# Attention: the transpose of a tile's maxima behind the transposes of the older tile's probabilities

## The diff under test

TensorE makes the eight transposes of tile n-1's probabilities before the transpose of tile n's maxima, not after it. ScalarE copies the first half of the transposed probabilities, then the transposed maxima, then the second half, where it copied the maxima first. Nothing is added or removed.

```diff
@@ TensorE, step @@
                         values(n - 2, (u - 2) % QT, par if u >= 2 else 1 - par)
+                    if exists(n - 1, NT):
+                        turn(n - 1, (u - 1) % QT)
                     if exists(n, NT):
                         turn_maxima(n, u)
-                    if exists(n - 1, NT):
-                        turn(n - 1, (u - 1) % QT)
                     feed_b(u, j, par, q)
                     if exists(n, NT):
                         subtract(n, u)
@@ ScalarE @@
+            def copy_turned(n, u, h):
+                need(ac, turned, n, per=2, k=h + 1)
+                ac.activation(PT[:, u % 2, h * 512:(h + 1) * 512], pt_ps[h][:, :], ACT.Copy).then_inc(PT_ready, 1)
@@ ScalarE, step @@
+                    if exists(n - 1, NT):
+                        copy_turned(n - 1, u - 1, 0)
                     if exists(n, NT):
                         need(ac, max_turned, n)
                         need(ac, subbed, n - 2)
                         ac.activation(mT[0:S + 2 * H, u % 2, :].bitcast(F32R), sc_ps[(u + 1) % 2][0:S + 2 * H, 0:P],
                                       ACT.Copy).then_inc(max_flat, 1)
                     if exists(n - 1, NT):
-                        for h in range(2):
-                            need(ac, turned, n - 1, per=2, k=h + 1)
-                            ac.activation(PT[:, (u - 1) % 2, h * 512:(h + 1) * 512], pt_ps[h][:, :], ACT.Copy)\
-                                .then_inc(PT_ready, 1)
+                        copy_turned(n - 1, u - 1, 1)
```

## The program it belongs to

```python
q = _split_heads(query @ Wq.T + bq)
k = _split_heads(key_in @ Wk.T + bk)
v = _split_heads(value @ Wv.T + bv)
scores = jnp.einsum('bhqd,bhkd->bhqk', q, k) / jnp.sqrt(jnp.float32(D_K))
scores = jnp.where(pm == 0, jnp.float32(-1000000000.0), scores)
scores = scores + src_mask
p_attn = jax.nn.softmax(scores, axis=-1)
x = jnp.einsum('bhqk,bhkd->bhqd', p_attn, v)
...
x = x + jnp.tanh(g_xattn[0]) * _L0_xattn_ref(_layernorm(x, axis=-1), ctx_1024, ctx_1024, ...)
```

## The kernel as it stood

| | us |
|---|---|
| median of 3 runs | 841.36 |
| range of the runs | 840.61 to 841.5 |
| the profiled execution, its time | 840.62 |
| the profiled execution, its span | 838.8 |

### Profiler output for the unedited kernel

The page is one execution under the profiler, slowest core; times in us unless marked ns, Lnnn a source line. Parts: engine busy times, 40 slices in busy tenths (PEclk is TensorE's granted clock), DMA queues, the critical chain, the costliest instruction groups (busy, mean ns, idle before and its releaser), DMA issues. The chain is left out here.

```text
span 838.8 us, 25065 instructions
## 1 busy us (share of the span) xinstructions
PE 687.2 (82%) x8074; PEld 537.5 (64%) x8075; DVE 621.5 (74%) x2328; ACT 523.0 (62%) x1115; POOL 280.1 (33%) x293
## 2 busy tenths in 40 slices
PE   1789999999999999999841049999999999969870
PEld 0466666666666666666530039999999999946550
DVE  5477888888888888888671838766666666628998
ACT  1667778777777777777521025566666666638983
POOL 2000022233322233323256305555555555620000
PEclk9999999999999999999975569999999999989995
DMA  4111102122211222310111842222222222243552
GB/s 122 38 40 39 53 27 71 59 77 77 75 48 57 59 75 77 88 34 34 37 52 61 259 70 64 73 76 76 76 76 76 76 76 76 76 124 106 161 151 90
DMA packets 75728, 64.59 MB, mean 77 GB/s; under 512 B 8320, under 2 KB 62848, under 8 KB 75648
## 3 DMA queue, kind: packets, MB, share of 16 engines
q1 hardware_dynamic: 54448, 33.50, 15.6%
q0 software_dynamic: 8448, 17.45, 6.5%
q10 hardware_dynamic: 12752, 12.58, 4.6%
HBM read 36.22 MB, written 23.09 MB: 71 GB/s over the span
## 5 line engine op out<-in xcount | busy, mean ns | idle before, releaser
L171 POOL DMA_INDIRECT expert_lists<-xn,slots x128 | 124.3, 971 | 331.3 <-PE pair L422 299.7
L1150 ACT ACTIVATE hT<-pair,b1g_c,gate_c 128x256 f32<-128x256 f32 x272 | 138.6, 563 | 92.4 <-PE pair L78 87.2
L1297 POOL DMA_INDIRECT expert_results<-y,dest x136 | 143.9, 1058 | 129.6 <-DVE y L1266 108.6
L1110 PE MATMUL pair<-w,hT 128*128 x1088 | 134.7, 277 | 0.0
L1110 PEld LDWEIGHTS pair<-w,hT 128*128 128x128 f32 x1088 | 127.1, 192 | 1.8 <-issue 0.4
L549 DVE TENSOR_REDUCE mx<-pair 128x16 f32<-128x1024 f32 x64 | 77.9, 1217 | 15.7 <-PE pair L376 14.2
L76 PE MATMUL pair<-rT,w_now 128*128 128x256 f32 x276 | 84.4, 306 | 2.6 <-DVE rT L70 2.6
L1237 DVE CAST w_now<-w 128x1024 fp32r x71 | 50.8, 715 | 38.5 <-issue 37.2
L78 PE MATMUL pair<-rT,w_now 128*128 128x256 f32 x276 | 78.7, 285 | 0.0
L872 ACT ACTIVATE prob<-pair 128x1024 f32<-128x1024 f32 x64 | 65.8, 1028 | 20.7 <-PE pair L393 19.7
L77 PE MATMUL pair<-rT,w_now 128*128 128x256 f32 x276 | 78.6, 285 | 0.0
(11 more groups left out here) (176 smaller groups left out, 1428.8 us busy)
## 6 DMA issues: line engine op xcount, KB each, us to landing
rows<-expert_lists SPq DMA_DIRECT2D x70, 130.0 KB, 2.1
yin<-expert_results SPq DMA_DIRECT2D x16, 512.0 KB, 5.3
x_all<-in_x SPq DMA_DIRECT2D x16, 256.0 KB, 4.4
cT<-in_ctx_T SPq DMA_DIRECT2D x16, 256.0 KB, 2.8
pad_k<-in_mask_BxS_ik SPq DMA_DIRECT2D x16, 256.0 KB, 4.0
xn2T<-x2T ACTq DMA_DIRECT2D x16, 256.0 KB, 2.3
out<-res ACTq DMA_DIRECT2D x7, 512.0 KB, 4.7
expert_results<-y,dest POOLq DMA_INDIRECT x136
```

Of the source, the lines that this page charges most:

```text
L171: po.indirect_dma_start(lists[:, :], bass.IndirectOffsetOnAxis(ap=m.slots[:, par, t, k:k + 1], axis=0), m.xn2[:, par, t, :], None).then_in ...
L1110: last = pe.matmul(y_ps[par][:, h * D:(h + 1) * D], hT[:, par, c, h * P:(h + 1) * P], w2[:, bass.ds(e, 1), c, :].rearrange("p a d -> p (a ...
L1150: ac.activation(hT[:, par, c, :], h_ps[par][c // 2][:, (c % 2) * SL:(c % 2 + 1) * SL], ACT.Gelu, bias=b1g_c[:, c, bass.ds(e, 1)], scale=ga ...
L1297: po.indirect_dma_start(results[:, :], bass.IndirectOffsetOnAxis(ap=dest[:, par, h, :], axis=0), y[:, par, h, :], None).then_inc(sent[par] ...
```

## A guess before measuring

The prediction took TensorE to bind the attention stage, busy about nine tenths of every slice. Its terms, -22.6 + 7 + 4.5 = -11.1 us, gave 830.3 us, between 824.5 and 836.5.

## Timing with the edit

Change in run time: -2.1%.

| | before | after |
|---|---|---|
| median of all runs, us | 841.43 (10 runs) | 822.90 (9 runs) |
| range of the runs, us | 839.01 to 844.04 | 819.46 to 826.99 |
| the profiled execution: time, span, us | 840.62, 838.8 | 824.5, 822.6 |

The ratio is 0.9786, with a 95% interval of 0.9763 to 0.9809: 16 to 20 us faster, 18.5 us by the medians.

What follows compares the result with a forecast made beforehand.

Steps and rivals of the forecast that it cites:

- The gap is filled: First and last tiles of a quad: the eight transposes fill TensorE's idle wait for VectorE's split of the maxima, -22.6 us.
- The middle tiles pay for the lost cover: Two middle tiles in each of 14 quads: the transposes no longer cover the trip through ScalarE, 0.2 to 0.3 us each, +7 us.
- ScalarE is late in the second tile since its norms wait for the scatter: Second tile of a quad: the maxima's copy stands behind another 0.6 us; 0.5 us charged in 9 quads, +4.5 us.
- The way to the other side: All 59 tiles: subtraction waits another 0.6 us for the half copied first, +35 against -22.6 us, 854 us; chance of slower 0.07.

## Afterwards

### Why the prediction was wrong

The main cause of the outcome: TensorE bound the attention stage (busy in nine tenths of it), and in the first and last tile of each quad of four it stood idle for about 0.7 us until VectorE had split the maxima. Eight transposes that needed nothing new now run in that gap. The period of these tiles fell from 6.33 to 5.53 and from 6.38 to 5.67 us, 23.1 us over the stage; the kernel went from 841.4 to 822.9 us. With TensorE's order changed alone, and ScalarE's left as it was, the kernel took 820.2 us; with the change in the middle tiles alone it took 842.2, as before.

Predicted were 830.3 us and a range down to 824.5. Point by point:

- *The gap is filled, -22.6 us.* Right in mechanism: the outer tiles gave 23.1 us, where their waits for the split had been 22.4 us over the whole stage. A step lost 0.71 or 0.80 us, a little more than its idle time of 0.65 or 0.74. That the predicted sum came so near is partly luck, since it counted 2.1 us of waits in middle tiles and left out 1.8 us of outer ones at the start of the stage. The Trainium skill, "Perfetto Trace Analysis", section "Optimization Strategy", advises to look for the gaps of the engine that binds and for the semaphore behind each. This case agrees: one line of the waits carried the gain.
- *The middle tiles pay for the lost cover, 0.2 to 0.3 us each, +7 us.* This step failed. The subtraction there does wait for ScalarE's copy now, but it comes only 0.09 us later in the third tile and 0.01 in the second, 1.4 us in 14 quads. The prediction set the trip from the start of the maxima's transpose to the end of their copy, 0.69 us, against the feeder of 0.35 us that would be left to cover it. Three things were wrong with that. The maxima's transpose has its own place on TensorE, 0.15 us before the change, and covers that much of the trip itself. The 0.35 us is the third tile's feeder; the second tile's is 0.53 us, and there the price is nil. And the trip became shorter: the subtraction starts 0.63 us after the maxima's transpose, whose weights now load while the eight transposes run, and whose copy starts 0.31 us behind it instead of 0.43. So the third tile waits about 0.1 us, not 0.2 to 0.3. The Trainium skill, "TensorE: Matmul & The Clock Gate", section "Architectural detail: the array is 16× 32×32, not 1× 128×128", says that TensorE's queue can pull weight loads ahead of matmuls in flight; the trace agrees, with a load 0.11 us ahead of its own matmul, during the older ones. Two runs with four buffers for the rows that the scatter reads, which keep its waits out of the sum, bound the price: 819.2 us (ratio 0.972) with the whole change, 818.4 (0.973) with the middle tiles left in the old order, where a price of 7 us asked for 811 to 813. These times alone leave room for some 3 us either way; the small price itself is read from the traces.
- *ScalarE is late in the second tile since its norms wait for the scatter, 0.5 us in 9 quads, +4.5 us.* Right in mechanism, and in size as near as can be told, but the size was made up otherwise. ScalarE waits there until GpSimd's scatter of older rows has released their buffer, and this wait grew from 8.1 to 17.3 us. The copy of the first half ahead of the maxima does cost 0.5 us in a late tile: after waits of 2.47 and 2.46 us the step was 7.54 us with it and 7.05 us with ScalarE in the old order. But only five tiles were so late, about 2.4 us; the rest came from the longer waits, one of 3.0 us, and from the slower clock behind that one, 1.6 us. Measured by giving the kernel of before and that of after four buffers, the scatter cost 5.9 us more in the traces and about 4 us, give or take 3, by the times of the runs.
- *The way to the other side, ScalarE late in every tile, 854 us.* It did not come: ScalarE was busy 63% of the span, and the usual steps are the same whether its copies stand in the new order or the old.

So the sum -22.6 + 7 + 4.5 had one term of the wrong size, the middle tiles' 7. With 1.4 in its place it gives -16.7 us, close to what the two traces show (-16.2), and 824.7 us; the medians differ by 18.5.

One small thing stays open. The kernel with the change in the outer tiles only took 826.1 us where 819 to 822 were expected, though its profiled execution, at 824.0 us, has every usual step as short as expected. That execution lost 3.0 us at the opening of the stage, beside the same kernel with four buffers; whether the slower ones did too, no trace shows.

### What to carry to other kernels

Where one engine binds and waits each round for a short chain on another, move work that is already ready into that gap, and take the gain from the summed wait in the binding engine's own rows, in the rounds that the change reaches: here 22.4 us of wait gave 23.1. Price the cover that is lost elsewhere by the spacing of starts in the running stream, for each kind of round by itself, and count what the moved instruction itself covers. Move only what fills the gap: here TensorE's order gave all of the gain, and ScalarE's new order gave nothing and cost 0.5 us in every late tile. Then ask which wait on a slower path, here a buffer held by a scatter, the shorter round will reach sooner, and whether one more buffer frees it.

### What the runs showed of the hardware

Once, TensorE's clock fell behind a stall, when work had already resumed. In the step of 8.1 us in which TensorE was busy for 6.33 us the granted clock was 1.00; then, with TensorE busy again without a gap for more than 1 us, it fell, and was 0.54 for 3.5 us (about the lower of its two levels, 1.2 GHz), and the next step took 7.57 instead of 5.96 us. Steps of 7.54 and 7.28 us elsewhere in the same trace were followed by no slower one, nor was one of 7.05 us with TensorE's order alone; so this one case doesn't show what made it fall. With four buffers, and so without such stalls, the granted clock stayed at 1.00 through that part of the stage:

```profile
300.00:400.00 100.00, 97.23 (x1551) 66.72 (x1550) 86.75 (x365) 74.61 (x148) 36.22 (x37) 1.00 0.21 58
```

In the long step, the wait for a quad's last scatter ended 4.5 us after GpSimd began its instruction (337.05 to 341.54), though that instruction's own row is 0.96 us long. Elsewhere in the same trace it ended 2.4 to 4.0 us after that instruction began. The row doesn't show when the buffer comes free.
